# A three-layer graph transformer on one core: last layer in blocks of eight tiles, offset added to x1 rows early, mask folded into a normalisation scale

## The chip, the cores and the metric

One Trainium2 chip, one core. Five engines run their own instruction queues: TensorE (PE, with its weight loads PEld), VectorE (DVE), ScalarE (ACT), GpSimd (POOL) and SyncE (SP), which here only issues DMAs. POOL issues the indirect DMAs. The metric is the device time of one execution in microseconds.

## The reference

A graph of 50,000 nodes (128 features) and 12,500 edges sorted by destination goes through a message-passing block and a graph transformer of three layers with eight heads. Cut to what matters:

```python
h = relu(layernorm(x));   x = x + gnn_block(h, edges)          # this sum is x1
h = relu(layernorm(x)) @ Wemb
for l in range(3):
    Q, K, V = h @ Wq[l] + bq[l], h @ Wk[l] + bk[l], h @ Wv[l] + bv[l]
    score = exp(clip(sum_per_head(K[src] * Q[dst]) / 4, -5, 5))
    attn = segment_sum(V[src] * score, dst) / (segment_sum(score, dst) + 1e-6)
    h = layernorm(h + attn @ Wo[l] + bo[l]) * ln1_g[l] + ln1_b[l]
    h = layernorm(h + relu(h @ W1[l] + b1[l]) @ W2[l] + b2[l]) * ln2_g[l] + ln2_b[l]
return x + h
```

A node without incoming edges has no attention term. The result is `x1 + h` for all nodes.

## The kernel before

Nodes are handled in 98 dense tiles of 512 rows (128 partitions by 4 rows); 25 chunks of 512 edges give 25 more sparse tiles, whose rows are the nodes that have incoming edges, with the attention term. A node with edges is thus computed twice: in its dense tile without attention (that row is worthless) and in a sparse tile (the true row). A layer is 123 tiles and the three layers 369, in one order `order` (23 dense tiles, then 25 times three dense and one sparse); a tile's number in it is `r`.

Before the layers there is a sort of the edges and an update phase, which makes x1 and the first `h`. In the layers every engine walks one loop over steps `v`, and calls each of its functions with the step less an offset. So tile `r` has its first statistics on DVE in step r, its normalisation on ACT in r+2, its feed-forward matmuls on PE in r+3 to r+5, its second statistics and `normalise2` on DVE in r+6, `rescale` on POOL in r+7, and its store by SP in r+9. `rescale` is two POOL tensor_tensors: `n_scaled = n_norm2 * g2_rows` (L764) and `n_out = n_scaled + c_rows` (L769); c_rows holds ln2_b, and for the first two layers the next layer's bo as well.

Attention of a chunk begins 12 steps before its sparse tile. POOL gathers the source and destination rows of a chunk in four steps, two indirect DMAs a step (`gather_rows`, L753). In each layer these gathers lie in steps 10 to 109 of 123; these 100 steps, 25 cycles of four tiles and a chunk, are called the chunk phase below. PE's `turn_edges` waits for the gathered rows. DVE's scans (`sum_weights` L1729, `sum_values` L1766) and `divide` (L1777) and the small `scales` (L1813, the shift n_sh) read two tiles of SBUF each.

In the last layer SP's `load_x1` (L555) fetches the tile's x1 rows from `x1_tab`, DVE's `add_x1` (L1847) adds them to n_out, dense tiles go to `out`, and sparse ones to a table `final_tab`. When all 369 tiles are stored, SP loads `final_tab` back tile by tile (L628) and POOL scatters the rows over `out`, 100 indirect DMAs (L784). The scatter may not run earlier, since a dense store would write the worthless row over it.

## Time and profile before

| what | value |
| --- | --- |
| time, median of 3 runs | 3294.33 us (3292.74 to 3298.04) |
| the profiled execution | 3294.26 us, its span 3292.5 us |
| busy share of the span | PE 86%, PEld 63%, DVE 87%, ACT 77%, POOL 71% |
| DMA | 417.52 MB, mean 127 GB/s |
| largest shares of the chain that ended last | DVE 32%, PE 27%, issue 17%, ACT 14% |

The span is the time from the first to the last instruction of the program. Shares over the whole span mix the sort, the update phase, the three layers and the scatter at the end, which have different limits; the rows below are therefore of stretches.

### The profile page before, as it was taken

The numbers are of one execution on the slowest core, as the hardware profiler recorded it, in microseconds if no ns is written. First come the engines' busy times: TensorE is split into PE (matmuls) and PEld (weight loads), VectorE is DVE, ScalarE is ACT, GpSimd is POOL, SyncE is SP. The second block draws the span as 40 slices with busy tenths as digits, with TensorE's granted clock in tenths as the row PEclk, the third lists the DMA queues.
The fourth block names the chain that finished last, engine by engine and source line by source line (L and its number), as shares of the span: only waits on it lengthen the run. The fifth ranks groups of instructions, "written<-read, shape, count | busy, mean of one in ns | idle before, by whom it ended". The sixth has DMA issues, their size and how long they took to land.

```text
span 3292.5 us, 62762 instructions
## 1 busy us (share of the span) xinstructions
PE 2839.6 (86%) x16863; PEld 2068.3 (63%) x16863; DVE 2862.3 (87%) x7962; ACT 2546.9 (77%) x5795; POOL 2335.0 (71%) x1958
## 2 busy tenths in 40 slices
PE   7967777777878999999999999999999999999910
PEld 2326666666766777777777677777776666666610
DVE  8879999999996899999987999999889999999920
ACT  1548898898897888888888888888887888787710
POOL 1665766676302888888758888888668888788476
PEclk9988999999999999999999999999999999999965
DMA  2035565454434333333334433343354555555432
GB/s 89 2 71 151 159 194 169 150 180 149 145 125 132 115 117 116 115 116 115 112 112 121 121 109 121 109 121 109 113 159 146 152 158 150 145 153 146 127 104 76
DMA packets 270700, 417.52 MB, mean 127 GB/s; under 512 B 87484, under 2 KB 92493, under 8 KB 269606
## 3 DMA queue, kind: packets, MB, share of 16 engines
q1 hardware_dynamic: 231974, 349.26, 33.9%
q0 software_dynamic: 38400, 64.48, 7.4%
q8 instruction: 135, 2.21, 0.3%
q14 instruction: 191, 1.56, 0.2%
HBM read 244.16 MB, written 170.76 MB: 126 GB/s over the span
## 4 chain that ended last, share of the span: by engine, by line
DVE 32%; PE 27%; issue 17%; ACT 14%; DMA 4%; POOL 3%; SPq 2%; DVEq 1%; ACTq 0%; POOLq 0%
PE ps L1079 8%; DVE x_bn L337 5%; DVE n_bn L337 5%; PE ps L1098 4%; PE ps L1097 4%; DVE n_norm L1836 4%; ACT n_norm L1298 3%; DVE x_sum L1561 3%; ACT n_relu L1321 3%; POOL sorted_tab L674 2%; DVE n_out L1847 2%; DVE x_out L1577 2%; PE ps L1096 2%; PE ps L1066 2%; ACT L1249 2%
## 5 line engine op out<-in xcount | busy, mean ns | idle before, releaser
L1079 PE MATMUL ps<-n_T,w 128*128 128x512 f32 x1476 | 702.7, 598 | 17.2 <-ACT n_relu L1321 14.0
L764 POOL TENSOR_TENSOR n_scaled<-n_norm,g_rows 128x512 f32<-128x512 f32 x369 | 480.7, 1303 | 324.3 <-DVE n_norm L1836 320.6
L769 POOL TENSOR_TENSOR n_out<-n_scaled,c_rows 128x512 f32<-128x512 f32 x369 | 557.3, 1510 | 102.3 <-POOL n_scaled L764 102.3
L1298 ACT ACTIVATE n_norm<-n_in,n_sh,n_rs 128x128 f32<-128x128 f32 x1476 | 604.0, 482 | 0.0
L1097 PE MATMUL ps<-w,n_relu 128*128 128x128 f32 x2952 | 571.3, 275 | 0.0
L1098 PE MATMUL ps<-w,n_relu 128*128 128x128 f32 x2952 | 571.1, 275 | 0.0
L1836 DVE TENSOR_SCALAR n_norm<-ps,n_bn,n_rs 128x128 f32<-128x128 f32 x1476 | 504.0, 403 | 13.5
L1097 PEld LDWEIGHTS ps<-w,n_relu 128*128 128x128 f32 x2952 | 446.2, 191 | 106.5 <-issue 106.5
L1079 PEld LDWEIGHTS ps<-n_T,w 128*128 128x128 f32 x1476 | 270.7, 190 | 359.1 <-issue 351.8
L1321 ACT ACTIVATE n_relu<-ps,folded 128x512 f32<-128x512 f32 x738 | 460.4, 675 | 3.4 <-PE ps L1079 3.4
L1098 PEld LDWEIGHTS ps<-w,n_relu 128*128 128x128 f32 x2952 | 448.5, 192 | 0.0
L1096 PE MATMUL ps<-ident,n_T 128*128 128x128 f32 x1476 | 402.7, 273 | 0.0
L753 POOL DMA_INDIRECT src_rows<-h_tab,src_place x300 | 370.0, 1233 | 44.6 <-issue 14.4
L1286 ACT ACTIVATE n_sd<-n_bn,eps 128x4 f32<-128x4 f32 x369 | 109.4, 296 | 344.7 <-DVE n_bn L337 344.5
L753 POOL DMA_INDIRECT dst_rows<-h_tab,dst_place x300 | 288.2, 961 | 97.4 <-issue 75.9
L337 DVE BATCH_NORM_STATS2 n_bn<-ps 128x6 f32<-128x256 f32 x738 | 278.1, 418 | 55.0 <-PE ps L1098 55.0
L1310 ACT ACTIVATE n_T<-ps,folded,vec_cols 128x512 f32<-128x512 f32 x369 | 280.4, 760 | 2.2 <-PE ps L1066 2.0
L1813 DVE SCALAR_TENSOR_TENSOR n_sh<-n_bn,n_rs 128x4 f32<-128x4 f32 x369 | 263.4, 714 | 12.8
L337 DVE BATCH_NORM_STATS2 n_bn<-n_in 128x6 f32<-128x256 f32 x738 | 269.9, 406 | 2.5 <-DMA n_in<-h_tab 2.5
L1096 PEld LDWEIGHTS ps<-ident,n_T 128*128 128x128 f32 x1476 | 210.6, 143 | 88.3 <-issue 88.3
L1066 PE MATMUL ps<-ident,n_norm 128*128 128x128 f32 x1476 | 224.9, 275 | 16.0 <-ACT n_norm L1298 15.0
L706 POOL DMA_INDIRECT x_in<-in_x,dst_x x100 | 117.9, 1179 | 134.2 <-DVE x_out L1577 111.3
(217 smaller groups left out, 6147.9 us busy)
## 6 DMA issues: line engine op xcount, KB each, us to landing
n_in<-h_tab SPq DMA_DIRECT2D x294, 256.0 KB, 2.7
h_tab<-n_out SPq DMA_DIRECT2D x246, 256.0 KB
x_tab<-x_out SPq DMA_DIRECT2D x123, 256.0 KB
h_tab<-h_out SPq DMA_DIRECT2D x123, 256.0 KB, 2.3
n_add<-x_tab SPq DMA_DIRECT2D x123, 256.0 KB
x_in<-in_x SPq DMA_DIRECT2D x97, 256.0 KB, 2.9
out<-n_out SPq DMA_DIRECT2D x97, 256.0 KB
e_rinv<-inv_tab SPq DMA_DIRECT2D x600, 32.0 KB
```

Source lines behind the costliest of these rows:

```text
L337: ins = dve.bn_stats(out[:, j:j + 2, :].rearrange("p j k -> p (j k)"), rows[:, j:j + 2, :].rearrange("p j f -> p f j"))
L753: pool.indirect_dma_start(out=rows[:, j, :], out_offset=None, in_=tabs[l][:, :], in_offset=bass.IndirectOffsetOnAxis(ap=at, axis=0)).then_ ...
L764: pool.tensor_tensor(out=n_scaled[q][:, :, :], in0=n_norm2[q][:, :, :], in1=wide(g2_rows[:, l, :]), op=ALU.mult).then_inc(f["scaled"], 1)
L769: ins = pool.tensor_tensor(out=n_out[q][:, :, :], in0=n_scaled[q][:, :, :], in1=wide(c_rows[:, l, :]), op=ALU.add)
L1066: tr = pe.transpose(blocks(0)[:, j, :], n_norm[r % 4][:, j, :], ident[:, :])
L1079: mm = pe.matmul(bank(1 + k), w1[:, l, k * P:(k + 1) * P], n_T[r % 4][:, :], start=True, stop=True)
L1096: pe.matmul(o, n_T[r % 4][:, c], ident[:, :], start=True, stop=False, is_transpose=True)
L1097: pe.matmul(o, n_relu[r % 4][:, 0, c], w2[:, l, 0, :], start=False, stop=False)
L1098: mm = pe.matmul(o, n_relu[r % 4][:, 1, c], w2[:, l, 1, :], start=False, stop=True)
L1298: ins = act.activation(n_norm[r % 4][:, j, :], n_in[r % 8][:, j, :], ACT.Identity, bias=n_sh[q][:, j:j + 1], scale=n_rs[q][:, j:j + 1])
L1321: ins = act.activation(n_relu[r % 4][:, k, :], bank(1 + k), ACT.Relu, bias=folded[:, l, 3 + k:4 + k])
L1836: ins = dve.tensor_scalar(n_norm2[q][:, j, :], blocks(3 + r % 2)[:, j, :], n_mv2[q][:, j, 0:1], n_rs2[q][:, j:j + 1], ALU.subtract, ALU.mult)
```

## The change

- **Scatter in rounds.** The last layer's 123 tiles form rounds of eight (ROUND). `rescale` writes into a ring n_res of 16 tiles. For a round SP loads x1 rows into n_add (eight deep) in steps 12 to 15 after the round's start, two tiles a step; DVE adds in steps 13 to 16, two tiles a step; SP stores the dense tiles to `out` in steps 14 to 17; POOL scatters the round's sparse tiles straight from n_res in steps 18 and 19. A round's loads wait until the scatter of the round before has landed.
- **Mask.** Dense rows of x1 now lie in `out` itself (SP's `store_x1` in the update phase), and a dense tile of the last layer reads, adds and writes them there. For a row whose node has edges the second normalisation's scale is multiplied by a mask `keep` of 0 or 1 (on DVE, 128x4, for the 98 dense tiles), so it writes back what it read. The mask is made from the edge counts in the sort (one tensor_scalar, 128x512), stored, and loaded in the update phase.
- **Offset early.** In the last layer `rescale` only multiplies. The add of c_rows moves to `refit`: during the first two layers, every second step, SP loads one of the 123 x1 tiles, POOL adds c_rows of the last layer to it in place (128x512), and SP stores it back.
- `final_tab` with its stores and loads, and the scatter after the loop, are gone; rings n_T, n_relu (4 to 3) and n_scaled (4 to 2) are shorter; the unused dst_idx copy is dropped.

The diff, cut to its core:

```diff
+        last = place_of["dense", L - 1, 0]
+        LAST = NT + EC
+        LOADS, JOINS, STORES, SCATTERS = 12, 13, 14, 18
+        REFIT_AT = 4
+        def refit_tile(v):
+            i, odd = divmod(v - REFIT_AT, 2)
+            return (i,) + (("dense", i) if i < NT else ("sparse", i - NT)) if 0 <= i < LAST and not odd else None
+        def refits_before(i, q):
+            return 16 * len(range(q, i, ROUND))
+        def round_pair(v, offset):
+            at, m = divmod(v - last - offset, ROUND)
+            return [last + i for i in (ROUND * at + 2 * m, ROUND * at + 2 * m + 1)
+                    if at >= 0 and 2 * m < ROUND and i < LAST]
+        def round_slots(at):
+            some = range(last + ROUND * at, last + min(ROUND * at + ROUND, LAST))
+            return [order[r][2] for r in some if order[r][0] == "sparse"]
+        def round_ending(v):
+            at, m = divmod(v - last - SCATTERS, ROUND)
+            return (at, m) if at >= 0 and ROUND * at < LAST else None
+        def scattered_by(at, q):
+            done = sum(1 for a in range(at) for c in round_slots(a) if c % 4 == q)
+            return 64 * (uses(q, EC, 4) + done)
+        def kept_by(at, q):
+            some = range(last, last + min(ROUND * at, LAST))
+            return stores_before(last, q) + 16 * sum(1 for r in some if order[r][0] == "dense" and r % 4 == q)
...
+            def refit_load(v):
+                t = refit_tile(v)
+                if t:
+                    i, kind, n = t
+                    if i >= ROUND:
+                        sp.wait_ge(refit_stored, 16 * (i - 2))
+                    sp.dma_start(some_of(n_add[i % ROUND], kind, n), x1_rows(kind, n)
+                                 ).then_inc(add_loaded[i % ROUND], 16)
+            def refit_store(v):
+                t = refit_tile(v)
+                if t:
+                    i, kind, n = t
+                    sp.wait_ge(refit_made, i + 1)
+                    sp.dma_start(x1_rows(kind, n), some_of(n_add[i % ROUND], kind, n)).then_inc(refit_stored, 16)
             def load_x1(v):
-                t = tile_of(v)
-                if t and t[2] == L - 1:
-                    r, kind, l, n = t
-                    if r >= 4:
-                        sp.wait_ge(f["joined"], r - 3)
-                    sp.dma_start(flat(n_add[r % 4]), rows_of(x1_tab, kind, n)).then_inc(add_loaded[r % 4], 16)
+                for r in round_pair(v, LOADS):
+                    kind, l, n = order[r]
+                    at, m = divmod(r - last, ROUND)
+                    if m == 0 and at:
+                        for q in range(4):
+                            sp.wait_ge(scattered[q], scattered_by(at, q))
+                    if at:
+                        sp.wait_ge(f["joined"], r - ROUND + 1)
+                    elif m == 0:
+                        sp.wait_ge(refit_stored, 16 * LAST)
+                    sp.dma_start(some_of(n_add[r % ROUND], kind, n), x1_rows(kind, n)
+                                 ).then_inc(add_loaded[r % ROUND], 16)
+            def store_out(v):
+                for r in round_pair(v, STORES):
+                    kind, l, n = order[r]
+                    rows = flat(n_res[r % (2 * ROUND)])
+                    if kind == "dense":
+                        sp.wait_ge(f["joined"], r + 1)
...
+                        sp.dma_start(target, rows).then_inc(n_stored[r % 4], 16)
...
-                load_x1(v - 5)
                 den_out(v - 5)
                 den_in(v - 6)
                 inv_out(v - 8)
                 inv_in(v - 9)
                 store_rows(v - 9)
-
-            for c in range(EC):
-                q, w = c % 4, place_of["sparse", L - 1, c]
-                sp.wait_ge(n_stored[w % 4], stores_before(w + 1, w % 4))
-                sp.wait_ge(f["normed"], STEPS)
-                sp.wait_ge(scattered[q], 64 * (uses(q, EC, 4) + c // 4))
-                sp.dma_start(flat(n_in[q]), rows_of(final_tab, "dense", c)).then_inc(n_loaded[q], 16)
+                store_out(v)
+                load_x1(v)
+                refit_load(v)
+                refit_store(v - 4)
...
                     wait_alone(pool, f["normed2"], r + 1, pool_passed)
...
+                    if l < L - 1:
+                        pool.tensor_tensor(out=n_scaled[r % 2][:, :, :], in0=n_norm2[q][:, :, :],
+                                           in1=wide(g2_rows[:, l, :]), op=ALU.mult).then_inc(f["scaled"], 1)
+                        wait_alone(pool, f["scaled"], r + 1, pool_passed)
...
+                    if l < L - 1:
+                        pool.tensor_tensor(out=n_res[r % (2 * ROUND)][:, :, :], in0=n_scaled[r % 2][:, :, :],
+                                           in1=wide(c_rows[:, l, :]), op=ALU.add).then_inc(f["joined"], 1)
+                    else:
+                        pool.tensor_tensor(out=n_res[r % (2 * ROUND)][:, :, :], in0=n_norm2[q][:, :, :],
+                                           in1=wide(g2_rows[:, l, :]), op=ALU.mult).then_inc(f["scaled"], 1)
+            def refit(v):
+                t = refit_tile(v)
+                if t:
+                    i, kind, n = t
+                    wait_alone(pool, add_loaded[i % ROUND], refits_before(i + 1, i % ROUND), pool_passed)
+                    rows = n_add[i % ROUND][:, :, :]
+                    pool.tensor_tensor(out=rows, in0=rows, in1=wide(c_rows[:, L - 1, :]), op=ALU.add
+                                       ).then_inc(refit_made, 1)
+            def scatter_slots(v):
+                ending = round_ending(v)
+                if not ending:
+                    return
+                at, m = ending
+                slots = round_slots(at)
+                if m == 0:
+                    for q in range(4):
+                        wait_alone(pool, n_stored[q], kept_by(at + 1, q), pool_passed)
+                if m < len(slots):
+                    c = slots[m]
+                    r = place_of["sparse", L - 1, c]
+                    wait_alone(pool, f["joined"], r + 1, pool_passed)
+                    for j in range(R):
+                        pool.indirect_dma_start(
+                            out=out[:, :], out_offset=bass.IndirectOffsetOnAxis(ap=last_idx[:, c, j:j + 1], axis=0),
+                            in_=n_res[r % (2 * ROUND)][:, j, :], in_offset=None, bounds_check=N - 1,
+                            oob_is_err=False).then_inc(scattered[c % 4], 16)
             for v in range(-5, STEPS + DRAIN):
                 for part in range(R):
                     gather_rows(v + 4 - part, part)
                 rescale(v - 7)
+                refit(v - 2)
+                scatter_slots(v)
...
+                    if l == L - 1 and kind == "dense":
+                        dve.tensor_tensor(n_rs2[q][:, :], n_rs2[q][:, :], keep[:, n, :], ALU.mult).then_inc(kept, 1)
+                        dve.wait_ge(kept, n + 1)
...
             def add_x1(v):
...
+                for r in round_pair(v, JOINS):
+                    kind, l, n = order[r]
+                    rows, added = n_res[r % (2 * ROUND)], n_add[r % ROUND]
+                    dve.wait_ge(f["scaled"], r + 1)
+                    dve.wait_ge(add_loaded[r % ROUND], adds_before(r + 1, r % ROUND))
+                    ins = dve.tensor_tensor(flat(rows), flat(rows), flat(added), ALU.add)
+                    ins.then_inc(f["joined"], 1)
```

## Rows read from the trace of the kernel before

**Rows 1.** Windows: us, busy us (xinstructions) of each engine, clock, DMA share, GB/s.

```profile
1110.00:1600.00 490.00, 481.93 (x2826) 349.75 (x2825) 448.83 (x1107) 418.91 (x880) 421.86 (x335) 1.00 0.38 116
1680.00:1764.00 84.00, 84.00 (x539) 64.73 (x538) 69.99 (x213) 72.46 (x171) 54.46 (x45) 1.00 0.44 130
1810.00:2290.00 480.00, 471.69 (x2773) 342.73 (x2772) 440.81 (x1085) 409.08 (x860) 413.11 (x328) 1.00 0.38 116
2500.00:2970.00 470.00, 449.63 (x2572) 315.05 (x2571) 451.78 (x1077) 380.03 (x793) 393.29 (x305) 1.00 0.51 151
3152.00:3292.50 140.50, 0.00 (x0) 0.00 (x0) 0.00 (x0) 0.00 (x0) 97.25 (x100) 0.50 0.27 85
```

**Rows 2.** Groups of POOL, 1810 to 2290 us: busy us, mean ns, idle before, releasers.

```profile
L769 POOL TENSOR_TENSOR n_out<-n_scaled,c_rows 128x512 f32<-128x512 f32 x82 | 134.1, 1635 | 22.8 <-POOL n_scaled L764 22.8
L764 POOL TENSOR_TENSOR n_scaled<-n_norm,g_rows 128x512 f32<-128x512 f32 x82 | 104.7, 1277 | 6.2 <-DVE n_norm L1836 5.2
L753 POOL DMA_INDIRECT src_rows<-h_tab,src_place x82 | 97.1, 1184 | 12.2 <-issue 4.0
L753 POOL DMA_INDIRECT dst_rows<-h_tab,dst_place x82 | 78.0, 951 | 25.9 <-issue 19.2 <-DVE n_norm L1836 6.7
```

**Rows 3.** Waits of POOL, 1810 to 2290 us: us in total, times, longest.

```profile
POOL n_out L769 <- POOL n_scaled L764: 22.8, 82, 0.6
...
POOL n_scaled L764 <- DVE n_norm L1836: 5.2, 19, 0.3
```

**Rows 4.** Timeline of POOL: start us, us, instruction, idle before it.

```profile
1917.50 0.98 POOL L753 DMA_INDIRECT src_rows<-h_tab,src_place  x1
1918.79 0.95 POOL L753 DMA_INDIRECT dst_rows<-h_tab,dst_place  x1 [0.30 <-issue]
1919.76 1.28 POOL L764 TENSOR_TENSOR n_scaled<-n_norm,g_rows 128x512 f32<-128x512 f32 x1
1921.31 1.27 POOL L769 TENSOR_TENSOR n_out<-n_scaled,c_rows 128x512 f32<-128x512 f32 x1 [0.27 <-POOL n_scaled L764]
...
1927.95 1.86 POOL L753 DMA_INDIRECT src_rows<-h_tab,src_place  x1
```

**Rows 5.** Timeline of DVE around the last of those rows.

```profile
1927.22 0.60 DVE L1813 SCALAR_TENSOR_TENSOR n_sh<-n_bn,n_rs 128x4 f32<-128x4 f32 x1
1927.75 1.27 DVE L1729 TENSOR_TENSOR_SCAN e_den<-same,e_den,e_exp 128x512 f32<-128x512 bf16 x1
```

**Rows 6.** DVE line L1813, 1810 to 2290 us: ns min/median/max.

```profile
L1813 DVE SCALAR_TENSOR_TENSOR n_sh<-n_bn,n_rs x82: 161/1207/1880, 1814.5 to 2289.2; 128x4 f32<-128x4 f32 x82
```

**Rows 7.** The same form in the update phase, line L1536.

```profile
L1536 DVE SCALAR_TENSOR_TENSOR x_sh<-x_bn,x_rs x246: 161/162/165, 229.9 to 1008.6; 128x4 f32<-128x4 f32 x123
```

**Rows 8.** Groups of DVE in the last layer, 2500 to 2970 us.

```profile
L1847 DVE TENSOR_TENSOR n_out<-n_out,n_add 128x512 f32<-128x512 f32 x76 | 88.9, 1169 | 0.0
...
L1813 DVE SCALAR_TENSOR_TENSOR n_sh<-n_bn,n_rs 128x4 f32<-128x4 f32 x76 | 28.0, 369 | 2.6
...
L1831 DVE RECIPROCAL n_rs<-n_sd 128x4 f32<-128x4 f32 x75 | 11.9, 159 | 0.0
```

**Rows 9.** DMA issues of the page: KB each, us to landing.

```profile
n_in<-h_tab SPq DMA_DIRECT2D x294, 256.0 KB, 2.7
```

**Rows 10.** Timeline of DVE at the end of the last layer.

```profile
3146.47 1.36 DVE L1836 TENSOR_SCALAR n_norm<-ps,n_bn,n_rs 128x128 f32<-128x128 f32 x4
3147.75 2.35 DVE L1847 TENSOR_TENSOR n_out<-n_out,n_add 128x512 f32<-128x512 f32 x2
3151.25 0.69 DVE L1847 TENSOR_TENSOR n_out<-n_out,n_add 128x512 f32<-128x512 f32 x1 [1.15 <-POOL n_out L769]
```

**Rows 11.** Timeline of POOL, the last scatter.

```profile
3282.43 0.97 POOL L784 DMA_INDIRECT out<-n_in,last_idx  x1 [0.30 <-issue]
```

**Rows 12.** Chain of waits in the scatter: start us, us, what.

```profile
3262.01 2.26 DMA out<-n_in,last_idx
```

**Rows 13.** DVE line L1389 of the sort, the form of the new mask's operands.

```profile
L1389 DVE TENSOR_TENSOR running<-running,node_ids x1: 692/692/692, 58.2 to 58.2; 128x512 f32<-128x512 f32 x1
```

More of the change, by code:

```diff
@@ L185, in build @@
         n_loaded = [sem(f"n_loaded{i}") for i in range(8)]
-        add_loaded = [sem(f"add_loaded{i}") for i in range(4)]
+        add_loaded = [sem(f"add_loaded{i}") for i in range(ROUND)]
+        keep_ready = sem("keep_ready")
+        kept = sem("kept")
+        refit_made = sem("refit_made")
+        refit_stored = sem("refit_stored")
         n_stored = [sem(f"n_stored{i}") for i in range(4)]
@@ L398, in adds_before @@
         def adds_before(r, q):
-            return 16 * sum(1 for w in range(q, r, 4) if order[w][1] == L - 1)
+            return refits_before(LAST, q) + 16 * sum(1 for w in range(q, r, ROUND) if order[w][1] == L - 1)
         def rows_of(tab, kind, n):
@@ L404, in rows_of, with ends @@
             return tab[base:base + TILE, :].rearrange("(p j) f -> p (j f)", j=R)
+        def ends(n):
+            return out[n * TILE:N, :].rearrange("(p j) f -> p (j f)", j=R)
         block = ctx.enter_context(nc.Block())
@@ L547, in _, with x1_rows @@
                     load_rows(v - rows_at)
-            def load_x1(v):
-                t = tile_of(v)
-                if t and t[2] == L - 1:
-                    r, kind, l, n = t
-                    if r >= 4:
-                        sp.wait_ge(f["joined"], r - 3)
-                    sp.dma_start(flat(n_add[r % 4]), rows_of(x1_tab, kind, n)).then_inc(add_loaded[r % 4], 16)
+            def x1_rows(kind, n):
+                if kind == "sparse":
+                    return rows_of(x1_tab, "node", n)
+                return ends(n) if n == NT - 1 else rows_of(out, "dense", n)
@@ new lines, in some_of @@
+            def some_of(t, kind, n):
+                return flat(t)[0:TAIL, :] if kind == "dense" and n == NT - 1 else flat(t)
+            def refit_load(v):
[6 more added lines that the diff above has]
+                                 ).then_inc(add_loaded[i % ROUND], 16)
@@ new lines, in store_out @@
+            def store_out(v):
[4 more added lines that the diff above has]
+                        sp.wait_ge(f["joined"], r + 1)
+                        if n == NT - 1:
+                            target, rows = ends(n), rows[0:TAIL, :]
+                        else:
+                            target = rows_of(out, "dense", n)
+                        sp.dma_start(target, rows).then_inc(n_stored[r % 4], 16)
@@ L771, in rescale @@
-                    ins.then_inc(f["joined"] if l < L - 1 else f["result"], 1)
+                    i = r - last
+                    if l < L - 1:
+                        pool.tensor_tensor(out=n_scaled[r % 2][:, :, :], in0=n_norm2[q][:, :, :],
+                                           in1=wide(g2_rows[:, l, :]), op=ALU.mult).then_inc(f["scaled"], 1)
+                        wait_alone(pool, f["scaled"], r + 1, pool_passed)
+                    if r >= 4 and i < 2 * ROUND:
+                        wait_alone(pool, n_stored[q], stores_before(min(r, last), q), pool_passed)
+                    elif i >= 2 * ROUND and order[r - 2 * ROUND][0] == "sparse":
+                        c = order[r - 2 * ROUND][2]
+                        wait_alone(pool, scattered[c % 4], scattered_by(i // ROUND - 1, c % 4), pool_passed)
```

114 lines of the change are left out of this document (48 added, 66 removed).

## The prediction, made before the changed kernel ran

> **What bounds the kernel now.** I read the windows by stage first, then POOL's groups, waits and timeline inside one stage, then DVE's long instructions, and last the chain of waits at the end. The windows show three kinds of stretch [rows 1]. In the chunk phases of the first two layers PE is busy 472 of 480 us, DVE 441 and POOL 413. In the chunk phase of the last layer DVE is busy 452 of 470 us and PE 450. In the last 140.5 us only POOL works.
>
> POOL's 86% in the chunk phase looks like room. It is not. POOL's four groups are busy 134.1 + 104.7 + 97.1 + 78.0 = 413.9 us, and the idle times in front of them are 22.8 + 6.2 + 12.2 + 25.9 = 67.1 us, together the whole 480 us [rows 2]. Nearly all of that idle time belongs to POOL's own instructions: 22.8 us is the second tensor_tensor waiting for the first, and the 0.30 us ahead of each second gather recurs whatever else happens [rows 3, 4]. POOL waits for another engine only 5.2 us, in 19 pieces [rows 3]. So POOL is full to 1%, beside a PE that is full to 2%: both would set the pace.
>
> One undisturbed POOL step is 0.98 + 0.30 + 0.95 + 0.02 + 1.28 + 0.27 + 1.27 us and some 0.15 us to the next, 5.2 us, or 20.8 us for four tiles [rows 4]. The window holds 82 tiles in 480 us, 23.4 us for four [rows 1, 2]. The rest is blocking: the source gather has a mean of 1.184 us where 0.98 is undisturbed, and the add 1.635 where 1.27 is; (0.204 + 0.365) x 82 = 46.7 us of the window, 2.3 us for four tiles [rows 2, 4]. The timeline shows by what: the gather at 1927.95 takes 1.86 us while the scan e_den runs from 1927.75 to 1929.02 [rows 4, 5]. It works the other way too: the tiny n_sh has a median of 1207 ns against 161 at best [rows 6], and the same form in the update phase, where POOL has no tensor_tensor, takes 161 to 165 ns [rows 7].
>
> **The change, part by part.** The profiled execution took 3294.26 us, practically the median of 3294.33, so the sum is made against it.
>
> *Scatter at the end.* Before, the last normalise2 ends at 3147.83 and the span at 3292.5: 144.7 us [rows 1, 10]. After, the last full round and one of three tiles remain behind that point. In order: the round's last two adds, 2.35 us as the pair in the trace [rows 10]; a store, 2.7 us like a load of that size [rows 9]; eight scatters of 0.97 + 0.30 us [rows 11], 10.2 us; their landing, 2.3 us [rows 12]; the next three loads, 2.7 us and 0.7 us of issuing; two adds, 2.0 us; a store, 2.7 us; four scatters, 5.1 us; and what follows the last scatter, from 3283.40 to 3292.5, 9.1 us [rows 1, 11]. That makes 40 us, a gain of 105 us. If the store lands while POOL is still busy it is 110; if the round before is late too, 98.
>
> *Offset moved to the first two layers.* 123 refits go into 246 steps, one in every second step, so 41 in the 82 steps of the window and 50 in each chunk phase. Each is a 128x512 add with a broadcast row, the form of L769. Undisturbed it takes 1.27 us, and 0.02 us where the wait ahead of it is long satisfied, as between gather and multiply [rows 4]: 41 x 1.29 = 52.9 us, less the 5.2 us in which POOL waits [rows 3], 47.7 us a window and, for 100 steps instead of 82, 58 us a layer. POOL can first fall behind by a part of a step before others wait for it: between 0 and one step of 5.9 us, I take 3. That leaves 55 us a layer, **110 us for both**. The nearest row with blocking in it is L769's mean, 1.635 us with 0.27 us of idle [rows 2]: (41 x 1.91 - 5.2) x 100/82 x 2 = 178 us is the upper bound. Below, up to all of the present 46.7 us of blocking could fall away if the engines' phases shift, which would pay for the refits: bound 0. I stay near the undisturbed price, since the scans and divides that block are as many as before. Outside the chunk phases the refits are free: POOL is busy 54 of 84 us there [rows 1].
>
> Each refit also puts a load and a store into SP's queue, and two waits: `refit_store` waits for POOL's refit, and the next step's row loads and the transfers of the softmax sums queue behind it. SP already waits there for the same POOL step's `rescale`; row loads run five steps ahead. The traffic, 63 MB in two layers of some 700 us, adds 45 GB/s to 116; the last layer runs at 151 [rows 1]. I cost both at nothing; if a refit had to wait for its load it would be 2.7 us each [rows 9], but the load is issued two steps, 11.7 us, earlier.
>
> *Last layer.* POOL loses one of two tensor_tensors a tile and gains four scatters a chunk. DVE's adds take 88.9 us for 76, with 0.69 us undisturbed, as the last single add of the kernel [rows 10], so 37 us is blocking; n_sh loses 28.0 - 76 x 0.16 = 16 us [rows 7, 8]. Half as many POOL tensor_tensors should return half, 26 us. The mask costs a 128x4 multiply for 98 of 123 tiles, 61 here: at least 0.16 us like the reciprocal ahead of it, and with n_sh's mean 0.37 us [rows 8]: 22 us. Net -4 us in the window, **-5 us** for the phase. Bounds: if DVE is freed as far as the earlier layers' pace, 25 cycles x (24.7 - 23.4) = -33 us [rows 1]; if the adds, now two a step in four of eight steps, are not evened out, 4 x 0.69 - 1.0 us of DVE's idle = 1.7 us a round, +22 us. The loads of a round wait in SP's queue until the last round's scatter has landed; behind them stand row loads, five steps ahead, and no softmax transfer of that step. I cost that at nothing; steps 18 and 19 hold 5.1 us of scatter each, which puts POOL some 5.5 us behind, and if PE's next gathered rows come late by half of it, that is +30 us over a dozen rounds.
>
> *Rest.* The shorter rings cost nothing: tile r's n_T and n_relu writes already wait for PE work queued behind the contraction of tile r-3, and n_scaled is POOL's own. The mask's tensor_scalar in the sort adds at most 0.7 us, the duration of a 128x512 DVE instruction there [rows 13]; its table is loaded early in the update phase, behind x loads that run five steps ahead.
>
> Sum: 3294.3 - 105 + 110 - 5 + 0.7 = **3295 us**.
>
> By the Trainium skill ("SBUF — State Buffer", Who interferes with whom) a DVE instruction with two SBUF inputs and a GpSimd instruction that reads SBUF exclude each other, and the later one "fully blocks"; so a refit would be blocked as often as the add it resembles. The trace agrees for n_sh, 161 against 1207 ns [rows 6]. With the undisturbed row the sum stays 3295 us; with the rule it is 3332 us, the second rival below.
>
> **The rivals.** *The refits fit in after all.* POOL's blocking gives way to them. For it: 46.7 us of POOL's time in the window is blocking, not work [rows 2]; against it: what blocks remains. Half hidden, the time is 3295 - 55 = 3240; hidden entirely, 3185, with nothing but the tail and the last layer moved.
>
> *The refits are blocked like the add* (slower). Place: POOL, chunk phases of the first two layers. Price: 1.635 + 0.02 us each, (41 x 1.655 - 5.2) x 100/82 - 3 = 73 us a layer, 147 in all: 3332 us; with the idle time of L769 as well, 178: 3363. For it: three long DVE instructions a chunk follow n_sh directly and get in whenever a tensor_tensor ends [rows 5]. Against it: those three block POOL already, 2.3 us of at most three times 1.27 for four tiles [rows 5]. It decides from 1.32 us a refit on, where the cost in two layers passes 113 us.
>
> *The last layer speeds up to the pace of the others:* -33 us instead of -5, 3267. For it DVE's blocking [rows 8], against it the mask and the doubled adds. It stays inside my forecast's spread.
>
> **How the numbers follow.** Forecast with the spread of tail, lag and last layer (about 3265 to 3325): 0.55. Refits half hidden, about 3240: 0.17. Hidden, about 3185: 0.08. Blocked refits or late gathers, 3330 to 3363: 0.20. The range 3235 to 3350 leaves out the hidden case, the lower part of the half hidden one and the upper part of the blocked one, some 0.2. A measurement of this kernel can tell about 0.2%, 6.6 us, from no change. The forecast's 0.55 splits into 0.21 faster, 0.12 same and 0.22 slower; with the first two rivals faster comes to 0.46, same 0.12, slower 0.42.
>
> **What would show it.** Chunk cycles of the first two layers: 23.4 us becomes 25.6 to 25.9 us for four tiles, PE's busy share there falls to 88 to 90%, and POOL's waits for DVE's n_norm disappear. If PE stays at 98% the refits were hidden. The mean of the refit and of L769 tells blocked from undisturbed. The span after the last normalise2 should be about 40 us, the last layer's cycle 24.0 to 25.0 us, and its mean add below 1.0 us. I am wrong most easily if POOL's blocking changes: it is 10% of the window, as large as the refits themselves.

## The result, and the profile after

The changed kernel takes 3260.29 us (median of 4 runs, 3256.49 to 3264.12) against 3295.69 (3292.74 to 3298.04) for the kernel before on the same chip: a ratio of 0.9887 [0.9873, 0.9902], 1.1% faster. The profiled execution took 3264.12 us, its span 3262.4. The forecast was 3295 us, no change; the range of 3235 to 3350 holds the result, the forecast itself misses it by 35 us, and the spread that it was given, about 3265 to 3325, by 5.

To see where the time went, the ends of the last `normalise2` instruction of each tile (L1836 before, L1961 after) cut the span into stages; a layer runs from its first tile's end to its last tile's. The cycle is four tiles' time, the mean over tiles 22 to 98 of the layer (19 cycles).

| stage, us | before | after | difference |
| --- | --- | --- | --- |
| to the first tile's end | 1039.2 | 1039.9 | +0.7 |
| first layer (cycle) | 686.1 (23.44) | 714.2 (24.45) | +28.1 |
| second layer (cycle) | 687.2 (23.45) | 736.1 (25.46) | +48.9 |
| last layer (cycle) | 728.1 (24.81) | 728.3 (25.21) | +0.2 |
| behind the last tile | 144.7 | 35.0 | -109.7 |

The two steps between layers add 1.7 us; the sum is -30.1 us, the difference of the two spans.

Windows of the three chunk phases and of the end of the kernel after (columns as in [rows 1]):

```profile
1164.00:1628.00 464.00, 445.35 (x2585) 319.24 (x2585) 401.88 (x1006) 382.95 (x798) 406.67 (x343) 0.99 0.52 153
1913.00:2394.00 481.00, 444.46 (x2563) 322.78 (x2561) 405.30 (x1005) 383.01 (x796) 424.55 (x340) 0.98 0.49 147
2618.00:3097.00 479.00, 449.42 (x2594) 319.15 (x2594) 442.13 (x1144) 382.89 (x797) 346.25 (x292) 1.00 0.49 147
...
3228.00:3262.40 34.40, 0.00 (x0) 0.00 (x0) 2.58 (x4) 0.00 (x0) 13.41 (x13) 0.50 0.17 58
```

In the first two layers PE has fallen from 98% [rows 1] to 96% and 92%. POOL's groups say why. First layer, 1164 to 1628 us, of the kernel after:

```profile
L867 POOL TENSOR_TENSOR n_res<-n_scaled,c_rows 128x512 f32<-128x512 f32 x76 | 110.3, 1451 | 20.8 <-POOL n_scaled L858 20.8
L858 POOL TENSOR_TENSOR n_scaled<-n_norm,g_rows 128x512 f32<-128x512 f32 x77 | 100.3, 1302 | 1.3
L845 POOL DMA_INDIRECT src_rows<-h_tab,src_place x76 | 76.9, 1012 | 11.2 <-issue 2.0 <-DVE n_in L1910 0.2
L845 POOL DMA_INDIRECT dst_rows<-h_tab,dst_place x76 | 74.4, 979 | 24.1 <-issue 23.5 <-DVE n_norm L1961 0.6
L879 POOL TENSOR_TENSOR n_add<-n_add,c_rows 128x512 f32<-128x512 f32 x38 | 48.2, 1268 | 0.0
```

Second layer, 1913 to 2394 us:

```profile
L867 POOL TENSOR_TENSOR n_res<-n_scaled,c_rows 128x512 f32<-128x512 f32 x75 | 102.7, 1370 | 21.2 <-POOL n_scaled L858 21.2
L845 POOL DMA_INDIRECT src_rows<-h_tab,src_place x75 | 97.5, 1300 | 11.1 <-issue 2.3
L858 POOL TENSOR_TENSOR n_scaled<-n_norm,g_rows 128x512 f32<-128x512 f32 x76 | 97.4, 1282 | 1.3
L845 POOL DMA_INDIRECT dst_rows<-h_tab,dst_place x76 | 72.8, 958 | 23.2 <-issue 23.2
L879 POOL TENSOR_TENSOR n_add<-n_add,c_rows 128x512 f32<-128x512 f32 x38 | 55.8, 1468 | 0.0
```

POOL's busy time in the window and the idle times in front of these groups make 406.7 + 20.8 + 1.3 + 11.2 + 24.1 = 464 us in the first layer and 424.6 + 21.2 + 11.1 + 1.3 + 23.2 = 481 in the second: the whole of either window. POOL's waits for DVE's n_norm [rows 3] are gone (0.6 us and nothing). POOL is now the only full engine there, and PE waits for it: 36.5 us in the second layer, 19 times, once a chunk, for gathered rows (waits of PE, 1913 to 2394 us; in the first layer 9.0 us, six times):

```profile
PE ps L1127 <- DMA dst_rows<-h_tab,dst_place: 36.5, 19, 2.5
```

The mean of 24.45 us hides two kinds of cycle in the first layer. Thirteen of its 19 cycles take 24.1 to 24.3 us, 0.7 more than before; the other six lie around two longer waits of PE and take 5.7 us more in all than six steady ones. One of the two waits (waits of PE, 1385 to 1420 us), and the five us behind it:

```profile
PE ps L1127 <- DMA dst_rows<-h_tab,dst_place: 3.7, 1, 3.7
...
1415.00:1420.00 5.00, 4.49 (x12) 2.94 (x13) 3.54 (x9) 2.52 (x6) 4.53 (x4) 0.50 0.33 93
```

PE waited 3.66 us up to 1415.51, and its granted clock was then 0.50, the 1.2 GHz level, for these five us; from 1425 it was 1.00 again. The cycle around it took 30.6 us.

The two layers differ in who is blocked. In the first, a refit has its undisturbed 1.268 us and the source gather 1.012 where it had 1.184 [rows 2]; in the second the refit takes 1.468 and the source gather 1.300. DVE's groups of the first window:

```profile
L1851 DVE TENSOR_TENSOR_SCAN e_den<-same,e_den,e_exp 128x512 f32<-128x512 bf16 x19 | 42.9, 2257 | 0.0
L1935 DVE SCALAR_TENSOR_TENSOR n_sh<-n_bn,n_rs 128x4 f32<-128x4 f32 x76 | 38.4, 506 | 2.6
```

And of the second:

```profile
L1851 DVE TENSOR_TENSOR_SCAN e_den<-same,e_den,e_exp 128x512 f32<-128x512 bf16 x19 | 41.3, 2174 | 0.0
...
L1888 DVE TENSOR_TENSOR_SCAN e_sum<-same,e_sum,e_val 128x512 f32<-128x512 bf16 x19 | 31.4, 1653 | 0.0
```

The same two groups in the first layer of the kernel before, 1110 to 1600 us:

```profile
L1813 DVE SCALAR_TENSOR_TENSOR n_sh<-n_bn,n_rs 128x4 f32<-128x4 f32 x84 | 76.9, 915 | 2.9
...
L1729 DVE TENSOR_TENSOR_SCAN e_den<-same,e_den,e_exp 128x512 f32<-128x512 bf16 x21 | 26.7, 1272 | 0.0
```

The scan e_den, 1.27 us before, now takes 2.2 us on average: there DVE waits where POOL waited before. But n_sh waits less, 506 ns for 915. In the first window that is 0.985 x 19 = 19 us more and 0.409 x 76 = 31 us less, so that the waiting on DVE's side has shrunk too, and not only moved over from POOL. One meeting in the timeline of the first layer, on POOL:

```profile
1294.48 0.95 POOL L845 DMA_INDIRECT dst_rows<-h_tab,dst_place  x1 [0.30 <-issue]
1295.44 1.28 POOL L858 TENSOR_TENSOR n_scaled<-n_norm,g_rows 128x512 f32<-128x512 f32 x1
1297.00 1.89 POOL L867 TENSOR_TENSOR n_res<-n_scaled,c_rows 128x512 f32<-128x512 f32 x1 [0.27 <-POOL n_scaled L858]
1298.85 1.26 POOL L879 TENSOR_TENSOR n_add<-n_add,c_rows 128x512 f32<-128x512 f32 x1
```

and on DVE:

```profile
1294.86 2.96 DVE L1851 TENSOR_TENSOR_SCAN e_den<-same,e_den,e_exp 128x512 f32<-128x512 bf16 x1
```

e_den begins at 1294.86 and ends at 1297.82, 1.1 us after POOL's n_scaled has ended at 1296.72; POOL's n_res ends at 1298.89, 1.07 us after e_den. Each has waited for the other in turn, and the refit behind them is undisturbed.

The end of the kernel in DVE's timeline, the last adds of the last full round:

```profile
3227.30 1.29 DVE L1971 TENSOR_TENSOR n_res<-n_res,n_add 128x512 f32<-128x512 f32 x2
```

and in POOL's, its last multiply and the last scatters:

```profile
3227.66 2.04 POOL L870 TENSOR_TENSOR n_res<-n_norm,g_rows 128x512 f32<-128x512 f32 x1 [1.78 <-DVE n_norm L1961]
3231.78 1.01 POOL L897 DMA_INDIRECT out<-n_res,last_idx  x1 [2.07 <-issue]
...
3240.75 0.97 POOL L897 DMA_INDIRECT out<-n_res,last_idx  x1 [0.30 <-issue]
3250.26 0.97 POOL L897 DMA_INDIRECT out<-n_res,last_idx  x1 [8.53 <-DMA out<-n_res]
...
3254.08 0.97 POOL L897 DMA_INDIRECT out<-n_res,last_idx  x1 [0.30 <-issue]
```

Eight scatters, 8.5 us in which the last round of three tiles is loaded, added and stored, four scatters: the chain that the prediction listed.

In the last layer the groups of DVE that answer to [rows 8], 2618 to 3097 us:

```profile
L1971 DVE TENSOR_TENSOR n_res<-n_res,n_add 128x512 f32<-128x512 f32 x78 | 65.3, 877 | 0.0
L1935 DVE SCALAR_TENSOR_TENSOR n_sh<-n_bn,n_rs 128x4 f32<-128x4 f32 x76 | 33.1, 436 | 2.6
...
L1956 DVE TENSOR_TENSOR n_rs<-n_rs,keep 128x4 f32<-128x4 f32 x57 | 9.3, 162 | 2.0
```

and two cycles of it, one round of eight tiles, as windows:

```profile
2717.70:2743.60 25.90, 24.16 (x146) 17.48 (x145) 24.86 (x63) 20.42 (x43) 19.65 (x16) 1.00 0.67 203
2743.60:2768.10 24.50, 22.89 (x131) 15.98 (x130) 21.72 (x60) 19.92 (x43) 18.10 (x16) 1.00 0.28 83
```

The round's adds come in four pairs (L1971). Three of them, at 2724.08, 2731.70 and 2738.15, lie in the first of the two cycles, and the fourth begins 0.6 us into the second:

```profile
2738.15 1.28 DVE L1971 TENSOR_TENSOR n_res<-n_res,n_add 128x512 f32<-128x512 f32 x2
...
2744.21 2.12 DVE L1971 TENSOR_TENSOR n_res<-n_res,n_add 128x512 f32<-128x512 f32 x2
```

An add is a quarter shorter than before (877 ns against 1169). DVE is busy 24.86 of 25.9 us in the first cycle, 96%, and 21.72 of 24.5 in the second, 89%, where it is not the engine that is full.

### The profile page after: what moved, and what is told of

Read it like the earlier page. It is cut to its first block, busy times and chain, and to the rows that moved or that the text cites. A ratio compares the mean times of both kernels' runs of the same rounds, so it can differ in the third digit from the quotient of the medians.

```text
span 3262.4 us, 63041 instructions
## 1 busy us (share of the span) xinstructions
PE 2857.9 (88%) x16863; PEld 2083.0 (64%) x16863; DVE 2822.1 (87%) x8061; ACT 2557.8 (78%) x5795; POOL 2288.0 (70%) x1958
## 4 chain that ended last, share of the span: by engine, by line
POOL 28%; DVE 25%; PE 19%; issue 18%; ACT 8%; DMA 1%; DVEq 0%; POOLq 0%; ACTq 0%; SPq 0%
POOL n_scaled L858 7%; PE ps L1199 6%; POOL src_rows L845 6%; DVE x_bn L343 5%; POOL dst_rows L845 5%; POOL n_res L867 4%; POOL n_add L879 3%; DVE x_sum L1681 3%; DVE n_bn L343 3%; PE ps L1218 3%; PE ps L1217 3%; DVE n_res L1971 2%; POOL sorted_tab L766 2%; DVE x_out L1697 2%; DVE n_norm L1961 2%
## 5 line engine op out<-in xcount | busy, mean ns | idle before, releaser
L1961 DVE TENSOR_SCALAR n_norm<-ps,n_bn,n_rs 128x128 f32<-128x128 f32 x1476 | 504.5, 404 | 13.5
L867 POOL TENSOR_TENSOR n_res<-n_scaled,c_rows 128x512 f32<-128x512 f32 x246 | 343.4, 1396 | 68.6 <-POOL n_scaled L858 68.6
L845 POOL DMA_INDIRECT src_rows<-h_tab,src_place x300 | 349.3, 1164 | 47.3 <-issue 15.9
L858 POOL TENSOR_TENSOR n_scaled<-n_norm,g_rows 128x512 f32<-128x512 f32 x246 | 316.6, 1287 | 65.0 <-DVE n_norm L1961 61.6
L870 POOL TENSOR_TENSOR n_res<-n_norm,g_rows 128x512 f32<-128x512 f32 x123 | 175.0, 1424 | 169.2 <-DVE n_norm L1961 168.6
L879 POOL TENSOR_TENSOR n_add<-n_add,c_rows 128x512 f32<-128x512 f32 x123 | 164.6, 1338 | 143.2 <-DMA n_add<-out 143.2
L1186 PE MATMUL ps<-ident,n_norm 128*128 128x128 f32 x1476 | 225.4, 276 | 24.2 <-ACT n_norm L1418 23.9
```

Of the source, the lines that this page charges most:

```text
L845: pool.indirect_dma_start(out=rows[:, j, :], out_offset=None, in_=tabs[l][:, :], in_offset=bass.IndirectOffsetOnAxis(ap=at, axis=0)).then_ ...
L858: pool.tensor_tensor(out=n_scaled[r % 2][:, :, :], in0=n_norm2[q][:, :, :], in1=wide(g2_rows[:, l, :]), op=ALU.mult).then_inc(f["scaled"], 1)
L867: pool.tensor_tensor(out=n_res[r % (2 * ROUND)][:, :, :], in0=n_scaled[r % 2][:, :, :], in1=wide(c_rows[:, l, :]), op=ALU.add).then_inc(f[ ...
L1961: ins = dve.tensor_scalar(n_norm2[q][:, j, :], blocks(3 + r % 2)[:, j, :], n_mv2[q][:, j, 0:1], n_rs2[q][:, j:j + 1], ALU.subtract, ALU.mult)
```

## The experiments

All start from the changed kernel. The theory: the refits cost what POOL's time in them costs, and how much of it is paid depends on which steps they stand in, since the steps decide who meets whom. Rivals: SP's queue and the traffic of the refits; a fixed price for any refit; for the last layer, its scatters, its adds or its mask. A single time is that of one execution. How far a stage varies by itself is seen in the kernels that leave it as the change has it: the first layer takes 713.2 to 716.1 us in them, the second 729.3 to 737.6, the last 727.8 to 729.8.

**Refit on four columns** (leaves out the offset for the other 508 columns of x1; loads, stores and waits stay).

```diff
-                    rows = n_add[i % ROUND][:, :, :]
-                    pool.tensor_tensor(out=rows, in0=rows, in1=wide(c_rows[:, L - 1, :]), op=ALU.add
+                    rows = n_add[i % ROUND][:, 0, 0:4]
+                    pool.tensor_tensor(out=rows, in0=rows, in1=c_rows[:, L - 1, 0:4], op=ALU.add
```

> Refit adds only a 128x4 corner instead of 128x512; its load, its store and all waits stay (so the last offset is missing from the output). If POOL's time is what the refits cost (my theory), the chunk cycles of the first two layers return from 24.45 and 25.46 us for four tiles to 23.4 to 23.6 us and the kernel ends 70 to 80 us earlier than the changed one, near 3185. If the added DMA traffic or the waits in SP's queue cost it (rival), the cycles stay above 24.3 us and the time stays near 3260.

Measured 3198.85 us, 61 us less than the change where 70 to 80 were expected, with cycles of 23.62 and 23.76 us. The first two layers take 690.4 and 693.8 us, 4.3 and 6.6 over before: 66 of the 77 us that the refits cost are POOL's time in them. No run takes the other 11 apart. POOL's groups, first layer, 1160 to 1610 us:

```profile
L867 POOL TENSOR_TENSOR n_res<-n_scaled,c_rows 128x512 f32<-128x512 f32 x76 | 123.6, 1626 | 20.8 <-POOL n_scaled L858 20.8
...
L845 POOL DMA_INDIRECT src_rows<-h_tab,src_place x76 | 87.9, 1157 | 11.0 <-issue 2.8
...
L879 POOL TENSOR_TENSOR n_add<-n_add,c_rows 128x4 f32<-128x4 f32 x38 | 7.7, 202 | 0.0
```

With the long refit gone, the blocking of [rows 2] is back (1626 and 1157 ns against 1635 and 1184). So it was the refit that had displaced it.

**Refits without their transfers** (the adds run on what the first eight loads left; the x1 rows in memory don't get the offset).

```diff
                     if i >= ROUND:
-                        sp.wait_ge(refit_stored, 16 * (i - 2))
+                        return
...
-                    sp.wait_ge(refit_made, i + 1)
-                    sp.dma_start(x1_rows(kind, n), some_of(n_add[i % ROUND], kind, n)).then_inc(refit_stored, 16)
+                    return
```

> All 123 refit adds stay on POOL, but only the first eight are loaded and none is stored (the last offset is missing from the output). POOL's time as the cause: the first two layers stay at 714 and 736 us within 10 us each. DMA traffic or SP's queue as the cause: they return to 686 and 687 us and the kernel ends near 3185.

Measured 3256.78 us, the two layers 712.8 and 734.3 (714.2 and 736.1 with the transfers). Traffic, SP's queue and its waits cost at most 2 us a layer, which is no more than a layer varies by itself: the rival falls.

**Refits one step earlier** (REFIT_AT 3 for 4). A layer has 123 steps, so a refit in every second step stands beside the first and third gather step of each chunk in one layer, and beside the second and fourth in the next; this exchanges the two.

```diff
-        REFIT_AT = 4
+        REFIT_AT = 3
```

> REFIT_AT 3 instead of 4: every refit one step earlier. A layer has 123 steps, an odd number, so refits fall beside the first and third gather step of a chunk in the first layer and beside the second and fourth in the second; this swaps them. If that place decides what a refit costs (theory), the first layer takes about 736 us and the second about 714, the kernel stays within 10 us of 3260. If the second layer is slower for another reason (rival: its tables, its tiles, a state carried on), the layers keep 714 and 736.

Measured 3261.69 us, with the layers exchanged: 730.4 and 717.3. The refit takes 1480 ns on average in the first layer and 1272 in the second, the source gather 1261 and 1037. The price goes with the place, not with the layer. The refits from 1160 to 1620 us and from 1910 to 2370 us:

```profile
L879 POOL TENSOR_TENSOR n_add<-n_add,c_rows 128x512 f32<-128x512 f32 x36 | 53.3, 1480 | 0.0
...
L879 POOL TENSOR_TENSOR n_add<-n_add,c_rows 128x512 f32<-128x512 f32 x38 | 48.3, 1272 | 0.0
```

**Refits beside the first and third gather step in both layers.**

```diff
+        refit_steps = [REFIT_AT + 2 * i for i in range(LAST // 2)] + [
+            REFIT_AT - 1 + 2 * i for i in range(LAST // 2, LAST)]
...
-            i, odd = divmod(v - REFIT_AT, 2)
+            if v not in refit_steps:
+                return None
+            i = refit_steps.index(v)
```

> Refits beside the first and third gather step in both layers (one step earlier from the 62nd on). If the place decides (theory), the second layer also takes about 714 us and the kernel about 3238 to 3245. If it does not (rival), the second layer stays at 736 and the kernel at 3260.

Measured 3240.25 us (3239.16 to 3244.24), a ratio to before of 0.9837 [0.982, 0.9853]: the layers take 714.3 and 716.7. The second layer's groups (1910 to 2370 us) now look like the first's:

```profile
L849 POOL DMA_INDIRECT src_rows<-h_tab,src_place x75 | 78.5, 1046 | 11.0 <-issue 2.6
...
L883 POOL TENSOR_TENSOR n_add<-n_add,c_rows 128x512 f32<-128x512 f32 x37 | 47.7, 1288 | 0.0
```

**Refits in the steps without gathers, the rest beside the first gather step and some beside the third.** Steps 6 to 9, 110 to 132 and 233 to 255 take one refit each (50). Of the other 73, one stands beside the first gather step of each of the 50 chunk cycles, and a second beside the third step in the first 12 cycles of the first layer and the first 11 of the second; four counters instead of one keep the stores in order.

```diff
+        free = [*range(6, 10), *range(110, 133), *range(233, 256)]
+        beside = [s + 4 * k for s, n in ((10, 25), (12, 12), (133, 25), (135, 11)) for k in range(n)]
+        refit_steps = sorted(s - 2 for s in free + beside)
```

> 50 of the 123 refits go into POOL steps without gathers (one a step: four at the start of the first layer, 23 around each of the two layer changes), 73 beside the first gather step of every chunk cycle and the third of some. Theory (POOL is full only in the chunk phases; a refit there costs about 0.56 us as in the run with the first and third step): the first two layers take about 700 to 708 us each and the kernel 3212 to 3228. Rival (a refit costs the same anywhere): 3240.

Measured 3205.39 us (3201.67 to 3209.96), a ratio to before of 0.9732 [0.9716, 0.9748]: faster than both kernels. The layers take 695.3 and 695.8 us, 9 over before each, with cycles of 23.55 and 23.50. The window of the first layer's chunk phase:

```profile
1160.00:1610.00 450.00, 443.06 (x2610) 318.88 (x2609) 388.13 (x1014) 384.06 (x802) 392.27 (x333) 1.00 0.48 147
```

and POOL's groups in it:

```profile
L857 POOL DMA_INDIRECT src_rows<-h_tab,src_place x76 | 74.6, 981 | 11.2 <-issue 2.0
...
L891 POOL TENSOR_TENSOR n_add<-n_add,c_rows 128x512 f32<-128x512 f32 x27 | 34.3, 1269 | 0.0
```

This is less time than was expected (700 to 708 us a layer, 3212 to 3228 in all). Neither source gather nor refit is blocked (981 and 1269 ns), and PE is busy 98% again. The cycles one by one show why so little is lost. Four cycles with two refits each, and four with one:

```profile
1185.40:1281.90 96.50, 93.35 (x546) 66.66 (x545) 85.79 (x213) 80.42 (x169) 84.67 (x72) 1.00 0.52 155
1493.60:1585.70 92.10, 92.10 (x546) 66.44 (x545) 77.55 (x213) 80.47 (x170) 80.16 (x68) 1.00 0.45 140
```

With two, a cycle takes 24.1 us, as in the first layer of the change. With one it takes 23.0, 0.4 less than the 23.4 before without any, and PE is busy all the time. So one refit a cycle, 1.27 us of POOL's work, is more than paid by the blocking that it displaces, and the second costs 1.1 us. Of the 9 us a layer that are left, 7 and 8 lie in the first 22 tiles of the two layers, where PE waits 4.6 and 4.8 us at once for gathered rows. The last tiles of a layer, where from step 110 on every step has a refit, take as long as before (122.5 and 122.3 us from tile 98 on, for 122.3).

**The offset left in the last layer** (refits gone, `rescale` multiplies and adds there as before).

```diff
-                refit(v - 2)
...
-                    if l < L - 1:
+                    if True:
                         pool.tensor_tensor(out=n_scaled[r % 2]
```

> Rounds and mask stay, but there are no refits: rescale adds the offset in the last layer as before the change (rows whose dense tile is stored after their scatter get it twice, so the output is off there). Theory (POOL bounds a chunk cycle once its own work passes PE's): first two layers back at 686 to 694 us; last layer's cycle 20.8 + 5.1 for scatters + about 2 of blocking, 27 to 28.5 us for four tiles instead of 25.2, the layer 770 to 810 us, the kernel 3225 to 3270. Rival (POOL has room in the last layer): cycle below 25.8 and the kernel near 3185 to 3200.

Measured 3256.77 us: the first two layers are as before (686.5 and 687.5), the last takes 802.4 instead of 728.3, with a cycle of 27.93, the mean of cycles of 32 and 24.1 us that take turns. POOL is busy 448 of 530 us there (2550 to 3080) and idle for its own reasons in most of the rest, and PE waits 57.3 us, in eight pieces, for gathered rows:

```profile
PE ps L1121 <- DMA dst_rows<-h_tab,dst_place: 57.3, 8, 7.9
```

So the offset costs 74 us in the last layer and 77 in the first two as the change places it, but 18 as the run before places it: the move is right, its placement wastes it.

**The last layer: one scatter for four; half of the adds; both; no mask.** The scatters run for one column of rows in four; every second add takes four columns of 512; the mask's multiply goes.

```diff
-                    for j in range(R):
+                    for j in range(1):
                         pool.indirect_dma_start(
```
```diff
+                    some = slice(0, 4) if (r - last) % 2 else slice(0, R * P)
-                    ins = dve.tensor_tensor(flat(rows), flat(rows), flat(added), ALU.add)
+                    ins = dve.tensor_tensor(flat(rows)[:, some], flat(rows)[:, some], flat(added)[:, some], ALU.add)
```
```diff
-                    if l == L - 1 and kind == "dense":
-                        dve.tensor_tensor(n_rs2[q][:, :], n_rs2[q][:, :], keep[:, n, :], ALU.mult).then_inc(kept, 1)
-                        dve.wait_ge(kept, n + 1)
```

> Only one of the four scatters of each sparse tile is issued (three quarters of these rows are missing from the output). If the scatters, eight in two steps on POOL, make the next gathers late and hold the last layer (theory), its cycle falls from 25.2 to 23.8 to 24.6 us for four tiles and PE's waits for gathered rows there vanish; if the doubled adds hold it (rival), the cycle stays at 25.0 or above. The tail shortens by nine scatters of 1.27 us in both cases, to some 24 us.

> The second add of each pair in the last layer touches 128x4 elements only (x1 is missing from these tiles). If the two adds a step hold the last layer (rival of the run before), its cycle falls from 25.2 to about 24.4 us for four tiles, with the slow and the fast cycle, 26.0 and 24.5 us, becoming alike; if late gathers hold it, it stays above 24.9.

> Leaves out, in the last layer, three of a chunk's four scatters and all but four columns of every second add of x1 rows, so most rows of the result lack one or the other; in time the last layer loses both of the loads that its odd cycles and its even cycles carry. One of them alone left the mean cycle of four tiles at 24.9 to 25.0 us (25.2 with both). If the last layer is held by the two together, the one in the cycles with the scatters and the other in the cycles with the adds, the mean cycle comes to about 24.0 us and the layer from 728 to about 700 us, the time to about 3230. If a third thing holds it (the mask's small instruction on DVE, the chain of the second normalisation, TensorE), the gains only add, 24.6 us and 714 us, the time about 3248.

> Leaves out the multiply by the mask in the last layer, so dense rows of nodes with edges are not restored. If the prediction's price holds, 98 instructions of 0.16 to 0.37 us on DVE are 16 to 36 us that DVE sheds, and where DVE sets the pace the last layer falls from 728 to 700 to 712 us. If the mask only lengthens the wait of the tiny instructions that stand ahead of the second normalisation, and something else holds the pace, the layer stays at 726 to 728 us.

| run | time, us | last layer, us | mean cycle, us | its two cycles, us |
| --- | --- | --- | --- | --- |
| the change | 3260.29 | 728.3 | 25.21 | 26.0, 24.5 |
| one scatter | 3245.37 | 721.3 | 24.96 | 25.6, 24.3 |
| half adds | 3256.49 | 721.3 | 24.89 | 25.9, 23.9 |
| both | 3232.53 | 715.4 | 24.65 | 25.5, 23.8 |
| no mask | 3260.16 | 727.7 | 25.36 | 26.6, 24.3 |

The two cycles are those in which the alternation settles; stage times are of the profiled execution. The gains of the first two add up (7 and 7 us, together 13), and the longer cycle hardly moves, so neither of the first two expectations came true as it stood. The mask is worth less than the layer varies by itself. (The single scatter also shortens what is behind the last tile, 22.4 us for 35.0, and in the run with both the second layer took 729.7 us, so that its whole time falls by more than the last layer's.) That pointed to a third thing, or to the adds that were left: in the run with both, an add on all columns and one on four together still filled 0.97 to 1.84 us of DVE in each of the four steps. Hence the last run.

**Every add on four columns.**

```diff
-                    ins = dve.tensor_tensor(flat(rows), flat(rows), flat(added), ALU.add)
+                    ins = dve.tensor_tensor(flat(rows)[:, 0:4], flat(rows)[:, 0:4], flat(added)[:, 0:4], ALU.add)
```

> Every add of x1 rows in the last layer on four columns of 512 only, so the result lacks x1 in the rest; steps, waits, loads, stores and scatters stay. If the adds, two in a step in four of eight steps, fill DVE in every second cycle (26.0 us against 24.5), the cycles come to one length, at or below the lighter one's 23.8 us of the run with both loads cut, as far as TensorE's 22.4 to 24.5 us of work allows: a mean of 23.8 to 24.4 us, the layer at 695 to 710 us, the time at 3228 to 3243. If the doubled loads and stores of those cycles hold them instead, they stay near 25.5 us and the layer near 715 to 721 us.

Measured 3210.28 us. The last layer takes 687.5 us, 41 less and below the 695 to 710 expected, its cycles 24.0 and 23.4. (Of the other 13 us to the profiled execution of the change, 7 lie in the second layer, 729.3 us, and 4 ahead of the layers, where nothing was changed.) Its window:

```profile
2600.00:3050.00 450.00, 441.18 (x2587) 317.25 (x2586) 402.68 (x1144) 382.78 (x799) 337.96 (x293) 1.00 0.52 158
```

and DVE's group of the adds:

```profile
L1971 DVE TENSOR_TENSOR n_res<-n_res,n_add 128x4 f32<-128x4 f32 x78 | 24.0, 347 | 0.0
```

PE is busy 98%, as in the first two layers before the change. So DVE's adds hold the last layer, and neither the doubled loads and stores nor the scatters hold it without them. Whether it is the adds' sum or their crowding into part of the steps is not shown: halving them gave 7 us of the 41, and no run spreads them.

## Why the prediction was right and wrong

- **What bounds: half right.** POOL and PE were both full to 1 or 2% in the first two layers; POOL's load of one refit in two steps made it the bound, and taking POOL's work out of the refits gives 66 of the 77 us back. But a tenth of POOL's fullness before was blocking, which gives way: with one refit a cycle, the cycle fell to 23.0 us, from 23.4 before and as much in the changed kernel without refits (686.5 us a layer). POOL was full, and yet not at its limit.
- **The scatter at the end: right.** 35.0 us against 40; the difference is in the last two adds, 1.29 us where the pair of [rows 10] had 2.35 (they begin before POOL's multiply of 3227.66, and here that is the one drawn out, 2.04 us), in the landing, loads, adds and stores of the last round, 8.53 us for 10.4, and in what follows the last scatter, 7.35 us (3255.05 to 3262.4) for 9.1.
- **The refits: this step failed.** 110 us were predicted, the first two layers lost 28.1 + 48.9 = 77. The sentence that is wrong is "I stay near the undisturbed price, since the scans and divides that block are as many as before". They are as many (four n_sh and one e_den a chunk), but they meet POOL differently. POOL's blocking, over 1.27 us for the add and 0.98 for the source gather, was 0.569 us a tile before. After, in the first layer's window, it is 0.181 x 76 + 0.032 x 76 = 16 us instead of 43; with 48.2 us of refits, 4 us more in the two other groups and some 5 us of waiting gone, that is 48 - 27 + 4 - 5 = 20 us for 19 cycles, and the cycle did grow by 1.01 x 19 = 19. In the second layer it is 0.100 x 75 + 0.320 x 75 = 32 us instead of 43; the refits are 55.8: 56 - 11 - 5 = 40, and 2.01 x 19 = 38 was measured. The prediction had this as the lower bound's mechanism, named it as what would make it wrong, and gave it the wrong size: 27 and 11 of the 43 us, not 0. That the refits displace it is shown by the run on four columns, where it is back; that their place decides how much, by the exchanged layers and the run with both layers on the first and third step. Of the first layer's 19 us, 13 are 0.7 us in every cycle, and 6 come with PE's two long waits and its lower granted clock behind them, which the prediction had no term for.
- **By the Trainium skill** ("SBUF — State Buffer", Who interferes with whom) the one of the two that starts second waits for the whole of the first. The meeting at 1294.86 agrees in that the two exclude each other, e_den's 2.96 us against 1.27; the order it shows only in part, since e_den began after the gather of 1294.48 but 0.58 us before n_scaled, which kept its 1.28 us and went first as well. The prediction took from it that a refit is blocked as often as the add that it resembles, 3332 us; that doesn't follow from it, and the traces deny it: 1268 ns in one placement, 1468 in the other, beside an add of 1451 and 1370.
- **The rivals.** The 3260 us lie between the forecast and half hidden (3240 us), and no rival has the mechanism of both layers. Half hidden is the nearest, for the first layer alone: 28 us of 55; with both layers so placed the time is 3240.25, where the rival's figure was worked out from a half and not from the place. Hidden entirely (3185) is nearly reached by the placement with 9 us a layer, 3205. Blocked like the add (73 us a layer) happens in no placement tried; 49 is the most.
- **The last layer: -5 us predicted, +0.2 measured**, inside its bounds. The adds became 0.29 us shorter, 22 us over the window's 76, where half of their blocking, 18.5 us, had been taken; n_sh did not gain (436 ns for 369), and the mask takes 0.162 us rather than 0.37. So DVE was relieved by some 22 - 5 - 9 = 8 us in the window, more than the 4 of the sum, and the layer didn't gain. That the adds hold it even so is shown by the 41 us of the last run, more than the bound of -33; that the other bound, their crowding, is the reason stays argued, by the longer and the shorter cycle. That the sum came within 5 us of it is partly luck.
- **The rest:** +0.7 us in the sort and update phase, as taken. SP's queue and the refits' traffic were taken at nothing and cost at most 2 us a layer.

Together: 3295, less 33 for the refits, less 5 for the end, plus 5 for the last layer and 2 between the layers, is 3264, the profiled execution's 3264.12.

Of the signs that the prediction named, POOL's waits for n_norm are gone, and the mean add fell below 1.0 us (0.877); the cycles of 25.6 to 25.9 us did not come in the first layer (24.45), nearly in the second (25.46), PE's share there was 96 and 92% for 88 to 90, and the last layer's cycle 25.2 us for 24 to 25.

Still open: why the first and third gather step are the good places. The timelines show which instructions meet, not why the steps settle so. And whether spreading the adds of the last layer over all eight steps of a round returns part of its 41 us wasn't tried.

## What to carry to other kernels

When two engines block each other, an added instruction is not priced by its own duration, nor is the present blocking a fixed tax: bound it between "displaces blocking" and "adds blocking", and try the same work at other steps of the cycle before judging the move; here the same 123 instructions cost 77, 58 or 18 us, by the steps they stand in. An engine whose window is full can still take work for nothing when part of its fullness is blocking: look for the number of added instructions a cycle at which it stops being free (here one) before thinning or moving them. Steps in which it has little else to do take moved work too: a layer's last tiles did not grow with a refit in every step. See whether a period of the schedule (two steps here) divides the length of a pass (123), since otherwise its alignment changes from one pass to the next. Work that is gathered into rounds must be looked at cycle by cycle: a mean busy share of 92% hid a cycle in which DVE was busy 96% and one of 89%, and a mean cycle of 24.45 us hid a steady 24.1 and two stretches at a lower granted clock.

## What was unexpected of the hardware

The blocking between POOL and DVE moves and shrinks with the schedule: with the refits in, e_den went from 1272 to 2257 ns in the first layer while n_sh fell from a mean of 915 to 506, and POOL's source gather from 1190 to 1012. More work on POOL, at one 128x512 add of 1.27 us a cycle, made a cycle of four tiles 0.4 us shorter. An add of 128x4 on POOL took 202 ns, a sixth of the 128x512 one's 1268 for a 128th of its elements.
